# Token mixer of a four-stage transformer tower: output projection and first norm moved into the gelu expert loop, gate products tied to the counting rounds, first mixer put beside the weight preparation

**Profiler page.** How to read it: one execution, slowest core, us unless ns; L and a number is a source line. 1 busy time by engine, 2 the same in 40 slices (tenths; PEclk the granted TensorE clock), 3 DMA queues, 4 the chain that set the end, 5 groups by cost and what they waited for, 6 DMA issues and landing times. The chain is left out here.

```text
span 2346.2 us, 22393 instructions
## 1 busy us (share of the span) xinstructions
PE 1647.3 (70%) x7352; PEld 1173.5 (50%) x7352; DVE 1597.3 (68%) x2591; ACT 1194.0 (51%) x2057; POOL 566.2 (24%) x386
## 2 busy tenths in 40 slices
PE   2679676953848958774666977687475895878447
PEld 1368555622537845641444865564243684556134
DVE  5179775696447967669536977577844796766964
ACT  2247364473715736446452755456553473744636
POOL 3320001440611000423163000052243200023407
PEclk9779887786858969767686987887776797977768
DMA  6340200020032100002013020001102302000200
GB/s 251 94 103 12 82 1 5 19 90 28 5 79 70 66 24 1 5 27 100 9 47 94 18 85 1 5 19 54 63 5 56 91 11 81 1 5 18 108 10 9
DMA packets 35175, 108.45 MB, mean 46 GB/s; under 512 B 9274, under 2 KB 17788, under 8 KB 31565
## 3 DMA queue, kind: packets, MB, share of 16 engines
q1 hardware_dynamic: 34704, 106.41, 14.7%
q10 hardware_dynamic: 333, 0.39, 0.1%
HBM read 71.73 MB, written 9.31 MB: 35 GB/s over the span
## 5 line engine op out<-in xcount | busy, mean ns | idle before, releaser
L626 DVE TENSOR_TENSOR probsT<-ring,probsT 128x512 fp32r<-128x512 f32 (+3 forms) x512 | 324.4, 638 | 115.8 <-ACT probsT L620 114.8
L620 ACT ACTIVATE probsT<-ring 128x512 fp32r<-128x512 f32 (+3 forms) x512 | 285.3, 557 | 205.5 <-PE ring L597 204.1
L597 PE MATMUL ring<-columns_sb,probs 128*128 128x128 f32 x1856 | 310.5, 289 | 84.1 <-ACT probs L1349 44.2
L866 POOL TENSOR_TENSOR probsT<-probs,probsT 128x512 fp32r<-128x512 f32 x224 | 290.2, 1296 | 211.7 <-ACT probsT L1199 195.7
L597 PEld LDWEIGHTS ring<-columns_sb,probs 128*128 128x128 f32 x1856 | 229.9, 147 | 171.3 <-DVE probsT L626 48.8
L1212 ACT ACTIVATE probs<-scores,nmax 128x1024 f32<-128x1024 f32 (+7 forms) x256 | 236.4, 924 | 77.1 <-DVE nmax L1428 76.6
L872 POOL TENSOR_TENSOR st<-st,exponents 128x8 f32<-128x8 f32 (+1 forms) x24 | 49.5, 2062 | 932.9 <-DVE st L1422 793.2
L1428 DVE TENSOR_REDUCE nmax<-scores 128x1 f32<-128x1024 f32 (+7 forms) x256 | 252.4, 987 | 17.1 <-PE scores L1054 10.5
L608 PE MATMUL context<-probsT,v_pad 128*128 128x512 f32 x448 | 201.2, 449 | 0.0
L1199 ACT ACTIVATE probsT<-probs 128x512 fp32r<-128x512 f32 x224 | 141.5, 632 | 91.7 <-PE context L1090 52.1
L611 PE MATMUL context<-probsT,v_pad 128*128 128x512 f32 x448 | 171.1, 382 | 0.7 <-DVE probsT L626 0.7
(11 more groups left out here) (344 smaller groups left out, 3782.6 us busy)
## 6 DMA issues: line engine op xcount, KB each, us to landing
a_gate<-in_gateT SPq DMA_DIRECT2D x20, 512.0 KB, 3.4
halves<-in_gateT SPq DMA_DIRECT2D x20, 512.0 KB, 3.6
region<-kept_m_hi SPq DMA_DIRECT2D x4, 2304.0 KB, 11.7
region<-kept_e_hi SPq DMA_DIRECT2D x4, 2048.0 KB, 9.3
region<-kept_m_lo SPq DMA_DIRECT2D x4, 1536.0 KB, 6.6
q_late<-q SPq DMA_DIRECT2D x16, 256.0 KB, 4.1
region<-kept_e_lo SPq DMA_DIRECT2D x4, 1024.0 KB, 4.8
region<-region SPq DMA_DIRECT2D x12, 256.0 KB, 4.5
```

Source lines behind the costliest of these rows:

```text
L597: ins = nc.tensor.transpose(R[k % 2][:, chunk(a)], probs[:, x % 2, a, chunk(j)], ident[:])
L620: nc.scalar.activation(probsT[:, 0, m % SPLIT, w:HALF], R[k % 2][:, w:HALF], ACT.Copy)\
L626: nc.vector.tensor_tensor(probsT[:, 1, m % SPLIT, w:HALF], R[k % 2][:, w:HALF], f(probsT[:, 0, m % SPLIT, w:HALF]), ALU.subtract).then_inc ...
L866: nc.gpsimd.tensor_tensor(probsT[:, 1, n % SPLIT, :], hidden[:, n % 3, :], f(probsT[:, 0, n % SPLIT, :]), ALU.subtract)\
```

**Starting point.**

- time, median of three runs: 2343.9 us
- profiled execution: 2348.05 us, its span 2346.2 us
- PE busy (TensorE matmul): 1647.3 us (70%)
- DVE busy (VectorE): 1597.3 us (68%)
- ACT busy (ScalarE): 1194.0 us (51%)
- POOL busy (GpSimd): 566.2 us (24%)
- granted TensorE clock, mean of the span: 0.797 of full speed
- stretch 479.8 to 516.0 us (counting rounds of the first pass): DVE busy 35.23, ACT 27.56, POOL 16.51, PE 22.11 us
- stretch 650.0 to 676.5 us (end of pass one to the norm of pass two): DVE busy 5.84, PE 5.59, POOL 3.22, ACT 2.84 us

**Reference program.**

```python
# A: the mixer
q, k, v = x @ Wq + bq, x @ Wk + bk, x @ Wv + bv
scores = einsum('btd,bsd->bts', q, k)
y = einsum('bts,bsd->btd', d_gamma * scores, v) @ Wo + bo     # d_gamma: 1024 x 1024
h = where(y >= 0, y, prelu_a * y)
h = h + attention_B(layernorm(h))
h = h + causal_attention_and_experts(layernorm(h))            # C, M
h = h + top64_cosine_attention(layernorm(h))                  # D
h = h + gelu_experts(layernorm(h))                            # E, two of eight experts by gate
```

**Patch.**

1. Preparation block and first mixer become one block. The first mixer's buffers move to places that the preparation leaves free (`first_tokens`). TensorE begins with the mixer's projections; ScalarE and VectorE take the mixer's copies and splits after their shares of the weights; the first two gate tiles are loaded before the prepared weights are stored, the other six after. Output projection, PReLU and norm of the first sequence are made at the end of this block.
2. In the loop, the output projection of the next sequence is made in rounds 25 to 28 of stage E, two chunks in each; PReLU and norm are made by VectorE in the last rounds and behind them. Half of the experts' sum is taken from PSUM earlier, in rounds 19 and 20, so that its bank is free for it. The next pass begins with the transpose of the normalised values.
3. In stage D, GpSimd starts each pair of gate products only when the threshold of the round is known. ScalarE copies score tiles 0 and 1 before the first round, and two more behind each round but the last.

```diff
@@ preparation block @@
 gpsimd:
+                gate_tokens(pool, first_tokens)
+                pool.wait_ge(sem("power_base"), 1)
+                raise_to(len(POWERS) - 1).then_inc(sem("powered"), 1)
 sync:
                 sp.wait_ge(sem("weights_lo"), 4)
+                load_gates(sp, first_tokens, range(2))
                 (stores of the gelu weights, the SwiGLU weights, qk_lo)
+                load_gates(sp, first_tokens, range(2, NC))
+                sp.wait_ge(sem("A_mix_copied"), 2)
+                bring_mix(sp)
 scalar:
+                act.wait_ge(sem("weights_lo"), 4)
+                round_tokens(act, first_tokens)
+                copy_values(act)
+                for s in range(NC):
+                    copy_scores(act, first_tokens, s)
+                keep_mix(act)
 vector:
+                split_queries(dve, first_tokens)
+                split_keys(dve, first_tokens)
                 (attention tables as before)
+                dve.wait_ge(sem("A_out"), 1)
+                step(rectified_low())
+                step(rectified())
+                (sums, centered, squares, first_base, power, first_normal)
 tensor:
+                project_tokens, value_tokens
+                retain_tokens(pe, first_tokens, first_positions)
+                positions(range(2, H))
+                mix_out(pe, range(NC))
@@ stage D @@
-        def gate_tokens(pool):
+        def gate_tokens(pool, a, in_rounds=False):
             for s in range(NC):
+                if in_rounds and s % 2 == 0:
+                    pool.wait_ge(sem("D_threshold"), s // 2 + 1)
                 pool.wait_ge(sem("A_copied"), s + 1)
...
+                    for s in range(2):
+                        copy_scores(act, next_tokens, s)
                     for k in range(COUNTS):
...
-                        for s in range(2 * k, 2 * k + 2):
-                            copy_scores(act, s)
+                        if k < COUNTS - 1:
+                            for s in range(2 * k + 2, 2 * k + 4):
+                                copy_scores(act, next_tokens, s)
@@ head of the loop @@
-                    by_token(R[1], fm2, tok_w["o"][:], D + 1, D, sem("A_out"))
-                    pe.wait_ge(sem("normalised"), 1)
                     turn(xn, sem("x_turned"))
...
-                    dve.wait_ge(sem("A_out"), 1)
-                    y = R[1][:]
-                    step(v.tensor_scalar(toks(sq[:]), y, 0.0, prelu[:, 0:1], ALU.min, ALU.mult))
-                    dve.wait_ge(sem("stored"), 16 * seq + 16)
-                    step(v.scalar_tensor_tensor(toks(h[:]), y, 0.0, toks(sq[:]), ALU.max, ALU.add))
-                    center(h[:])
-                    power(root_base(0, 1e-5 * 1e-5, 1.0 + 1e-5))
-                    scaled(xn[:], xc[:], roots[:, 0]).then_inc(sem("normalised"), 1)
@@ stage E @@
+                        if n in MIX_OUT_ROUNDS:          # 25, 26, 27, 28
+                            if n == MIX_OUT_ROUNDS[0]:
+                                pe.wait_ge(sem("mix_loaded"), 16)
+                                pe.wait_ge(sem("E_summed"), 1)
+                            mix_out(pe, range(2 * (n - MIX_OUT_ROUNDS[0]), 2 * (n - MIX_OUT_ROUNDS[0]) + 2))
...
+                        if n == NG + SPLIT + 1:
+                            experts_half("E", 0)
+                        elif n == 2 * NG - 3:
+                            dve.wait_ge(sem("A_out"), 1)
+                            before_step(rectified_low())
+                        elif n == 2 * NG - 2:
+                            dve.wait_ge(own, n_own[0])
+                            before_step(rectified())
+                        elif n == 2 * NG - 1:
+                            dve.wait_ge(own, n_own[0])
+                            step(sum_over_features(shift, f_tok[:]))
+                    step(v.tensor_scalar(shift, shift, -1.0 / D, None, ALU.mult))
+                    step(centered())
+                    squares_of(xc[:])
+                    power(first_base(), lambda dve: experts_half("E", 1))
+                    step(first_normal())
                     experts_sum("E").then_inc(sem("result"), 1)
```

More of the change, by code:

```diff
@@ L13 @@
+from collections import namedtuple
 from contextlib import ExitStack
@@ L45 @@
 SPLIT = 3
+MIX_OUT_ROUNDS = [25, 26, 27, 28]
 COUNTS = 4
@@ L283, in build @@
         gate = [gate_a[:, c, :] for c in range(6)] + [cosb[:, c, :] for c in range(2)]
-        a_q_hi, a_q_lo, a_keys, a_k_hi = (region[:, k * T:(k + 1) * T] for k in range(4))
         a_retained = nc.alloc_sbuf_tensor_at("a_retained", [P, 2, T], F32, offset=region_at + 4 * 4 * T)
-        a_gate = [nc.alloc_sbuf_tensor_at("a_gate", [P, T], F32, offset=region_at + 4 * 6 * T)[:], halves[:]]
+        a_gate = nc.alloc_sbuf_tensor_at("a_gate", [P, T], F32, offset=region_at + 4 * 6 * T)
+        next_tokens = TokenRoom(*(region[:, k * T:(k + 1) * T] for k in range(4)), a_retained, [a_gate[:], halves[:]])
+        first_room = at("first_room", 0, [P, 4 * T])
+        first_retained = nc.alloc_sbuf_tensor_at("first_retained", [P, 2, T], F32, offset=base + 4 * 4 * T)
+        first_gate = nc.alloc_sbuf_tensor_at("first_gate", [P, T], F32, offset=xc_at)
+        first_tokens = TokenRoom(*(first_room[:, k * T:(k + 1) * T] for k in range(4)), first_retained, [work[:], first_gate[:]])
         mix_kept = nc.alloc_sbuf_tensor_at("mix_kept", [P, T], F32, offset=k2_at)
@@ L355, in over_features, with project_tokens, value_tokens @@
             return ap.rearrange("p (c o) -> p c o", o=1).to_broadcast([P, NC, D])
+        def project_tokens(pe, which, dst):
+            for j in range(2):
+                ins = nc.tensor.matmul(dst[j], tok_w[which][:], fm2[0:D + 1, half(j)], start=True, stop=True)
+            ins.then_inc(sem(f"A_{which}"), 1)
+        def value_tokens(pe):
+            for c in range(NC):
+                ins = nc.tensor.matmul(R[1][:, c * D:(c + 1) * D], fm2[0:D + 1, chunk(c)], tok_w["v"][:], start=True, stop=True)
+            ins.then_inc(sem("A_v"), 1)
@@ new lines, in retain_tokens @@
+        def retain_tokens(pe, a, between=None):
+            pe.wait_ge(sem("A_split"), 3)
+            for s in range(NC + 1):
+                if s == NC - 2 and between:
+                    between()
+                if s < NC:
+                    if s >= 2:
+                        pe.wait_ge(sem("A_copied"), s - 1)
+                    for j in range(2):
+                        nc.tensor.matmul(S[s % 2][:, half(j)], a.keys[:, chunk(s)], a.q_hi[:, half(j)], start=True, stop=False)
+                        ins = nc.tensor.matmul(S[s % 2][:, half(j)], a.keys[:, chunk(s)], a.q_lo[:, half(j)],
+                                               start=False, stop=True)
+                    ins.then_inc(sem("A_scores"), 1)
+                if s >= 1:
+                    pe.wait_ge(sem("A_gated"), s)
+                    if s == 1:
+                        pe.wait_ge(sem("A_v_copied"), 1)
+                    for j in range(2):
+                        ins = nc.tensor.matmul(C[j][0:D, :], v_tok[:, s - 1, :], a.retained[:, (s - 1) % 2, half(j)],
+                                               start=(s == 1), stop=(s == NC))
+                    ins.then_inc(sem("A_products"), 1)
@@ new lines, in round_tokens, with copy_values @@
+        def round_tokens(act, a):
+            act.wait_ge(sem("A_q"), 1)
+            for j in range(2):
+                nc.scalar.activation(a.q_hi[:, half(j)], C[j][:], ACT.Copy).then_inc(sem("A_q_hi"), 1)
+            act.wait_ge(sem("A_k"), 1)
+            nc.scalar.activation(a.k_hi, S[1][:], ACT.Copy).then_inc(sem("A_k_hi"), 1)
+        def copy_values(act):
+            act.wait_ge(sem("A_v"), 1)
+            nc.scalar.activation(toks(v_tok[:]), R[1][:], ACT.Copy).then_inc(sem("A_v_copied"), 1)
@@ new lines, in copy_scores, with keep_mix @@
+        def copy_scores(act, a, s):
+            act.wait_ge(sem("A_scores"), s + 1)
+            if s >= 2:
+                act.wait_ge(sem("A_products"), s - 1)
+            nc.scalar.activation(a.retained[:, s % 2, :], S[s % 2][:], ACT.Copy).then_inc(sem("A_copied"), 1)
+        def keep_mix(act):
+            act.wait_ge(sem("A_products"), NC)
+            for j in range(2):
+                nc.scalar.activation(mix_kept[D:P, half(j)], C[j][0:D, :], ACT.Copy).then_inc(sem("A_mix_copied"), 1)
@@ new lines, in split_queries, with split_keys @@
+        def split_queries(dve, a):
+            for j in range(2):
+                dve.wait_ge(sem("A_q_hi"), j + 1)
+                nc.vector.tensor_tensor(a.q_lo[:, half(j)], C[j][:], f(a.q_hi[:, half(j)]), ALU.subtract)\
+                    .then_inc(sem("A_split"), 1)
+        def split_keys(dve, a):
+            dve.wait_ge(sem("A_k_hi"), 1)
+            nc.vector.scalar_tensor_tensor(a.keys, f(a.k_hi), parts[:, 0:1], S[1][:], ALU.mult, ALU.add)\
+                .then_inc(sem("A_split"), 1)
@@ new lines, in gate_tokens @@
+        def gate_tokens(pool, a, in_rounds=False):
```

(97 more changed lines are left out.)

38 lines of the change are left out of this document (24 added, 14 removed).

**Effect.** The edit saved 2.5% of the run time.

The changed kernel takes 2285.7 us (median of four runs, 2282.49 to 2288.17) beside 2343.8 us of the kernel before. The ratio is 0.9754, with a 95% interval of 0.974 to 0.9768.

The account below looks back on a forecast made before the run. The prediction took the serial pass heads, the counting rounds and the start's wait for preparation as bounds. Terms of -33, -24, -11 and +6 us summed to -62 us, giving 2282 us, range 2258 to 2308.

Parts of the forecast that it names:

- The head's size: Head of each pass: serial projection, PReLU and norm leave it; VectorE's late start stays; about 11 us in three passes, -33 us.
- The counting rounds: Stage D's threshold loop: five VectorE meetings with gate products avoided, 10 us a pass, about half returned; -24 us in all.
- The start: Preparation and first mixer: the mixer no longer waits for the whole preparation and ends near 76 us; -11 us.
- The gelu loop: Loop receiving the moved work: two norm operations meet GpSimd's products, projection fills TensorE's rounds; +1.5 us a pass, +6 us.

**Why the forecast of 2282 us was right, and which of its terms were not.**

**The main cause.** The three heads of a pass, from the last operation of the pass before to VectorE's first cast of stage B, are shorter by 16.2, 13.6 and 14.1 us, 44.0 of the 60.4 us that the span lost (2346.2 to 2285.8 us). In the kernel before, the end of a pass was followed by projection, PReLU, norm and transpose one after the other, while the other engines stood idle; from VectorE's last operation to its first cast of stage B it took 25.9 us in pass two. Now projection and norm are made inside the gelu loop, and it takes 9.7 us. With the head alone put back, the kernel took 2318.5 us at a ratio of 0.9908 to the kernel before, 36 us more than the changed kernel. In its trace the heads were 40.7 us longer and the stretches with the gelu loop 2.8 us shorter.

**The head's size: forecast 33 us, measured 44.** The forecast took VectorE's late start after the loop's jump as fixed and counted only the 10.6 us of the serial chain behind it, 11 us a pass; it measured 14.7 on average. That start is real: a memset that waits for nothing, put at the head of the kernel before, began 15.2, 10.1 and 12.8 us after the end of a pass. But it was no floor for what follows. In the changed kernel the first cast begins at 9.7 us, released by ScalarE. With the chain put back into the changed kernel, three instructions of VectorE ran from 9.7 us on and the fourth only at 15.0 us with no releaser. So a few instructions can be there early, and the changed kernel needs only two before 14 us. That the supply of instructions sets the late start is argued, from idle time without a releaser and from the DMA records: in the nine heads that had the norm, a transfer of an instruction queue ended 1.5 to 2.1 us before VectorE went on. In pass two of the kernel before no such transfer started from 654.4 to 662.3 us, where the loads of the pass kept the DMA engines 98% busy (655.3 to 662.3 us), and VectorE went on at 665.6 us. Whether the loads are the cause wasn't tried, and why the kernel before had no instruction early stays open.

**The counting rounds: forecast 24 us, measured 12.7.** The forecast had VectorE's small operations freed from meetings with gate products (a small operation that starts beside a product lasts until the product ends), and half of that lost again to ScalarE's second score copy. Both happened, and both sizes were off. The meetings were seven a pass and 14.4 us, not five and 10; the changed kernel has one of nearly 2 us in three passes and none in the fourth, 1.3 us on average. Of the 13.1 us freed, 9.9 were given back, not half: the rounds and the selection shrank from 60.5 to 57.4 us. The second score copy stands in front of the counts, and in pass one ScalarE began to count 5.7 us after the threshold in the second round and 4.3 us after it in the fourth. The forecast had that copy wait for the second gate product; it waited for TensorE. The product was done at 474.9 us, the copy began at 480.9. Between them TensorE made value products and scores, and its first value products took 3.2 to 3.7 us in the second round of every pass instead of 1.9 (in pass one at a granted clock of 0.50, after 4.3 us of idle time). With only that copy moved between two counts the changed kernel took 2271.8 us, 12 us less (ratio 0.9703). Without GpSimd's waits for the threshold it took 2296.6 us, as with the whole old order of products and copies (2297.0 us): the waits carry this part of the change, the earlier copies alone nothing that can be measured.

The Trainium skill, SBUF — State Buffer, section "Who interferes with whom", states that VectorE and GpSimd share a pair of ports as an exclusive lock, that a VectorE instruction with two SBUF inputs meets a GpSimd one that reads SBUF, and that the form of a scalar operation that also writes its accumulator doesn't. The traces agree: the 128x8 operation took 2.20 us beside a product and 0.17 us without one, and the counts of VectorE, which write an accumulator, took 1.27 us beside a product as without one. The same section says that on this chip a reduction never contends. The trace agrees here too: at the gelu loop's end, beside GpSimd's work, the first sum took 0.68 us, where centering and squaring took 1.71 and 1.64 us.

**The start: forecast 11 us, measured 6.4.** The weights' rests were ready at 28.6 us as before, and the mixer's first two tiles were through GpSimd at 40.3 us. The third then waited 18.5 us for its tile, until 58.8 us: the load was issued only at 47.2 us, behind the stores of the prepared weights on the same queue, and took until then to land. The mixer ended at 81.6 us instead of 89.2, where the forecast had 76; the norm, which before stood behind the block's end, now stands ahead of it, and 1.3 us of the 7.6 were lost there. With the first mixer in a block of its own again the kernel took 2289.8 us (ratio 0.9792), a cost of 9 us with an interval of about 6 us to each side; in its trace the first cast came 6.2 us later.

**The gelu loop: forecast 6 us of cost, measured 6.4 in the stretch that holds it.** That they agree is luck. Passes one and three took 1.2 and 1.3 us more, pass two 0.9 us less, pass four 4.8 us more. The windows of the gelu loop in passes one and four of the changed kernel (length, busy times with counts, then the granted clock):

```profile
581.20:637.90 56.70, 47.84 (x172) 29.10 (x172) 31.43 (x47) 40.15 (x69) 43.20 (x33) 0.88 0.02 5
...
2221.90:2281.70 59.80, 50.78 (x172) 31.28 (x172) 31.33 (x46) 40.15 (x69) 43.15 (x33) 0.81 0.02 5
```

The loop of pass four is 3.1 us longer with the same instructions; TensorE is busy 2.9 us longer in it, at a granted clock of 0.81 of full speed instead of 0.88. In windows of 10 us it had 0.50 and 0.56 up to 2240 us, near the lower of its two levels, 1.2 GHz, and 1.00 from there to 2270. That is no cost of the moved work: with the heads put back, where the gelu loop has nothing moved into it, the stretch from the check to the end of the last operation on `h` took 113.4 us in pass three, at 0.73, and 109.5 and 109.4 us in passes one and two, at 0.80. What the moved work costs is read from passes at the same clock, 0.79 to 0.80: this stretch takes 109.2 to 109.9 us in the two kernels without it, and 109.8 to 111.1 us in the changed kernel and in the three that differ from it only in the counting rounds' order or in the first block. By the means that is 0.9 us a pass, about 3.5 in all, where the forecast had 6; the rest is clock. What moved the clock in pass four wasn't tried.

**The sum came out closer than its terms.** The saving at the heads was under-estimated by 11 us, the rounds and the start over-estimated by 11 and 5, and 4 us came between the first cast and the first threshold, where nothing was changed. That is drift: the kernel before with two small VectorE operations added was 6 us faster than the kernel before in those same stretches. The total is right by errors that cancel, not by four right sizes.

**What to carry to other kernels.**

Work that stands alone at the head of a loop's pass is best moved into the last rounds of the pass before: here it hid under a stage with idle slots, at a cost of 0.9 us a pass for 14.7 saved, and left few instructions to be waited for after the jump. Where two engines block each other, moving the one out of the other's way is worth only what the engine that feeds them leaves: look for the wait that is now first in line (here a copy in front of the counts) and move that too. Where loads queue behind stores, look at the first tile behind them (here GpSimd waited 18.5 us for it).

**What the runs showed of the hardware that was not expected.**

- After the loop's jump VectorE stood idle until 10 to 15 us after the end of the pass, with no releaser in the timeline, while TensorE and ScalarE began after about 6 us. It went on 1.5 to 2.1 us after a transfer of an instruction queue had ended, in nine heads of nine. Where in the program this falls varies: three instructions were early in one kernel and none in another with nearly the same chain. In the changed kernel VectorE's third instruction, at 14.1 us, waits for TensorE in any case.
- A lead of 0.08 us is enough: without the waits for the threshold, a GpSimd product that started this much earlier turned a 0.17 us operation of VectorE into 2.29 us, once in every pass.
- Taking 5.1 us a pass out of the counting rounds, by a copy moved between two counts, brought 3 us: the stretch behind them took 113.2 to 113.8 us in all four passes, at a granted clock of 0.75 to 0.77 of full speed, instead of 110.5 to 111.2 us at 0.79 in three passes of the changed kernel.
